# Attention scores from fp32 q and k in 32-row groups, in place of stacks of bf16 parts

## Chip, cores and metric

The kernel runs on one Trainium2 chip, on all eight of its cores. Each core does 2 of the 16 batches and none speaks to another. The metric is the device time in microseconds of the slowest core.

## What is computed

Two blocks with residuals. The first is an attention with 16 heads of 16 columns, whose keys are the rows of x (masked behind a length per batch) plus one own key per query; the second a gated block of moving averages, which the change doesn't touch.

```python
query = seq2 + b_self
key = concatenate([seq1 + b_prev, seq2 + b_self], 1)
value = concatenate([seq1, seq2], 1)
q = (query @ Wq + bq) ; k = (key @ Wk + bk) ; v = (value @ Wv + bv)   # 16 heads of 16
score_prev = where(mask, einsum('bhqd,bhkd->bhqk', q, k[:, :, :l1]) * SCALE, -inf)
score_self = (q * k[:, :, l1:]).sum(-1, keepdims=True) * SCALE
weights = softmax(concatenate([score_prev, score_self], -1))
attn = weights[..., :-1] @ v[:, :, :l1] + weights[..., -1:] * v[:, :, l1:]
x = x + (attn @ Wo + bo)
x = x + second_block(x)    # gates, GELU, causal averages, layer norm
```

Per batch there are 256 queries, 256 keys and 256 columns, so a head's scores are a 256 x 256 matrix with a contraction over 16.

## The kernel before

The order of the work is written out by hand, engine by engine, with a semaphore for each step (`Signal`, `wait`). `B` is 2, `H` 16, `T` and `E` 256, `P` 128, `NB` 2.

*Start.* SyncE's queue loads weights and rows. x, x2 and Wq, Wk, Wv are split in a top and a rest (`cut`, `cut_copy`, `rest`), so that three fast `fp32r` products give q and k to the precision wanted (`split_product`). x carries two more columns with the shift vector, so the product's column `T` gives the bias (`bias_of`). TensorE runs 14 warming matmuls (`keep_warm`), then `q_of(0)`, `k_of(0)`, `ks_of(0)`, `q_of(1)`, `k_of(1)`.

*Stacks.* q and k are cut in three bf16 parts: ScalarE makes the first (`high`, L736) and the middle (`part_copy`, L728), VectorE the remainders (`middle`, L946, `lower`, L952). 24 DMAs (`stack_parts`, L327), 12 to a batch, set six pairs of parts of a head under each other, 96 rows, in `q_stack` and `k_stack`; row 96 holds the mask, rows 97 to 99 minus the row's maximum, again in three parts. So one bf16 matmul with 97 or 100 rows gives scores of a head.

*The loop over heads.* For each of the 32 heads (both batches) TensorE makes the scores with queries down the partitions (`max_scores`, L474), and VectorE takes the maximum over keys (`maximum`, L983). After eight heads `top_parts` splits the maxima, TensorE transposes them (`top_rows`, L483), ScalarE copies and sends them to `q_stack` (`top_copy`). 14 heads later (`LAG`) TensorE makes the scores once more with keys down the partitions (`scores`, L494), ScalarE takes the exponential (`weights`, L773), and after four heads `values` (L507) multiplies with v, four heads at once in the four groups of 32 columns of the array. Between the heads TensorE does quarters of other products (`after_max`) and late stages of batch 0 (`after_score`). The matmuls' fp32 results go to eight banks, and the list `uses` says which result takes which bank and what frees it.

*Tail.* After the loop come the second block of both batches, and batch 1's end of attention.

POOL (GpSimd) makes the rests of the weights, the mask rows (L1320) and later the averages' sums.

## Time and profile before

| | us |
|---|---|
| median of 3 runs (lowest, highest) | 120.58 (120.38, 122.16) |
| the profiled execution's own time | 120.31 |
| span of its slowest core, core 2 | 118.5 |
| TensorE busy in it | 99.9 (84%) |
| VectorE busy | 79.8 (67%) |
| ScalarE busy | 52.4 (44%) |
| GpSimd busy | 46.3 (39%) |

The page shows one execution on the slowest core. A group row tells how long a kind of instruction was busy and what its engine waited for; the chain of waits follows the work that ended last back to the start. PE is TensorE's matmuls, PEld its weight loads, DVE VectorE, ACT ScalarE, POOL GpSimd, SP SyncE. A fp32 matmul stands in the records as two matmuls.

### The profile page before, as it was taken

To read this page: it belongs to the slowest core of one execution; us is meant where nothing else is said; L and a number is where in the kernel's file an instruction comes from. 1 tells how busy PE (TensorE), PEld (TensorE's weight loads), DVE (VectorE), ACT (ScalarE), POOL (GpSimd) and SP (SyncE) were. 2 spreads that over 40 slices of the span, in tenths; PEclk is the share of its full clock that TensorE was granted. 3 is DMA by queue.
4 is the path that set the end of the run, shared out by engine and by line. 5 is a ranking of instruction groups with operands and counts; after the bars stand their busy time and mean duration, and the time that the engine had idled before them with its cause. 6 is when DMAs were issued, how large, how long until landed. Compare 5 with 4: busy or idle time off the path is not lost.

```text
span 118.5 us, 1938 instructions; the slowest of 8 cores (117.0 to 118.5 us)
## 1 busy us (share of the span) xinstructions
PE 99.9 (84%) x674; PEld 73.0 (62%) x674; DVE 79.8 (67%) x187; ACT 52.4 (44%) x106; POOL 46.3 (39%) x66
## 2 busy tenths in 40 slices
PE   5939968589799697999999995979999999899820
PEld 1318958378597463443667482857878978798500
DVE  2556696997978946976398950648984286719581
ACT  4946648730237646687665604574130411020200
POOL 6679564549000300000499300044557836632020
PEclk9995899855999999999999999999999999999999
DMA  2988489899606600000000000000000000000202
GB/s 56 181 272 218 96 251 235 125 276 228 166 9 171 183 10 3 0 4 0 10 0 0 0 0 6 0 0 0 0 3 0 0 8 0 0 0 0 89 0 89
DMA packets 6902, 7.96 MB, mean 67 GB/s; under 512 B 1525, under 2 KB 4871, under 8 KB 6893
## 3 DMA queue, kind: packets, MB, share of 16 engines
q1 hardware_dynamic: 6433, 7.35, 25.3%
q0 software_dynamic: 352, 0.45, 1.5%
q8 instruction: 5, 0.08, 0.3%
q10 hardware_dynamic: 108, 0.05, 0.2%
q14 instruction: 4, 0.03, 0.1%
HBM read 4.04 MB, written 0.52 MB: 39 GB/s over the span
## 4 chain that ended last, share of the span: by engine, by line
PE 46%; DVE 22%; issue 11%; DMA 6%; ACT 5%; POOL 5%; POOLq 1%; SPq 1%; DVEq 0%
PE o_bank L507 7%; PE x_bank L381 5%; PE m_bank L474 5%; PE s_bank L494 5%; DMA x2t<-in_x2t 5%; PE o_bank L381 4%; POOL qk_room L1372 4%; DVE row_max L983 4%; PE m_bank L552 3%; PE x_bank L390 3%; DVE x_rest L932 2%; DMA q_stack<-top_t 2%; DVE qf L1041 2%; PE o_bank L390 2%; PE m_bank L381 2%
## 5 line engine op out<-in xcount | busy, mean ns | idle before, releaser
L983 DVE TENSOR_REDUCE row_max<-m_bank 128x2 f32<-128x512 f32 x32 | 21.1, 688 | 5.2 <-PE m_bank L474 4.8
L773 ACT ACTIVATE probs<-s_bank 128x512 f32<-128x512 f32 x29 | 16.9, 598 | 10.5 <-PE s_bank L494 9.6
L474 PE MATMUL m_bank<-k_stack,q_stack 97*128 97x256 bf16 x64 | 13.6, 298 | 2.8 <-DVE row_max L983 1.9
L494 PE MATMUL s_bank<-q_stack,k_stack 100*128 100x256 bf16 x58 | 10.8, 276 | 1.3 <-ACT probs L773 1.0
L507 PE MATMUL o_bank<-probs,v_ones 128*32 128x256 f32 x128 | 10.0, 390 | 0.7 <-ACT probs L773 0.7
L1363 POOL TENSOR_TENSOR state_in<-far_in,mod_n 128x512 f32<-128x512 f32 (+1 forms) x4 | 4.6, 1165 | 12.5 <-DVE mod_n L1055 12.5
L1372 POOL TENSOR_TENSOR qk_room<-qk_room 128x448 f32<-128x448 f32 (+2 forms) x6 | 5.9, 976 | 7.1 <-DVE qk_room L1084 7.0
L474 PEld LDWEIGHTS m_bank<-k_stack,q_stack 97*128 97x128 bf16 x64 | 5.2, 106 | 5.1 <-DVE row_max L983 3.1
L494 PEld LDWEIGHTS s_bank<-q_stack,k_stack 100*128 100x128 bf16 x58 | 4.2, 99 | 6.3 <-ACT probs L773 2.9
L419 PE MATMUL o_bank<-warm 128*128 128x512 bf16 x20 | 6.7, 502 | 1.4 <-DVE warm L1149 1.4
L1381 POOL TENSOR_SCALAR soma_room<-blend,pow_col 128x256 f32<-128x256 f32 x2 | 0.9, 477 | 17.9 <-DVE blend L1212 17.9
L1372 POOL TENSOR_TENSOR qk_room<-qk_room,v_self 128x384 f32<-128x384 f32 (+3 forms) x8 | 5.9, 744 | 2.7 <-DVE v_self L1084 1.4
L1353 POOL TENSOR_TENSOR self_pv<-v_self,self_p 128x512 f32<-128x512 f32 x2 | 2.1, 1056 | 9.1 <-ACT self_p L764 9.1
L419 PEld LDWEIGHTS o_bank<-warm 128*128 128x128 bf16 x20 | 2.4, 123 | 5.0 <-issue 2.7
L507 PEld LDWEIGHTS o_bank<-probs,v_ones 128*32 128x32 f32 x128 | 2.6, 108 | 3.9 <-issue 2.1
L390 PE MATMUL x_bank<-wv_rest,x_top 128*128 128x256 f32 x12 | 5.0, 414 | 0.0
L1376 POOL TENSOR_TENSOR rstd<-var_eps,minus_half 128x2 f32<-128x2 f32 x2 | 1.4, 710 | 8.7 <-DVE var_eps L1126 8.7
L1041 DVE TENSOR_TENSOR_SCAN qf<-sp_u,x1t 128x256 f32<-128x256 f32 x4 | 3.9, 1025 | 0.0
L1066 DVE SCALAR_TENSOR_TENSOR kf<-qf,x1t 128x512 f32<-128x512 f32 x2 | 1.6, 824 | 3.4 <-ACT qf L820 3.4
L390 PE MATMUL x_bank<-wv_top,x_rest 128*128 128x256 f32 x12 | 3.8, 314 | 0.0
L390 PE MATMUL x_bank<-wv_top,x_top 128*128 128x256 f32 x12 | 3.7, 308 | 0.0
L718 ACT ACTIVATE x_top<-x_bits 128x516 fp32r<-128x516 f32 x4 | 2.5, 634 | 2.6 <-DVE x_bits L927 2.6
(281 smaller groups left out, 272.7 us busy)
## 6 DMA issues: line engine op xcount, KB each, us to landing
q_stack<-qk_room SPq DMA_DIRECT2D x12, 128.0 KB, 4.7
k_stack<-qk_room SPq DMA_DIRECT2D x9, 128.0 KB, 4.2
x2t<-in_x2t SPq DMA_DIRECT2D x2, 258.0 KB, 5.8
xt<-in_xt SPq DMA_DIRECT2D x2, 258.0 KB, 6.4
wg<-in_wg SPq DMA_DIRECT2D x1, 512.0 KB
out<-result SPq DMA_DIRECT2D x2, 256.0 KB, 2.1
k_stack<-qk_room POOLq DMA_DIRECT2D x3, 128.0 KB, 3.4
soma_room<-in_wq SPq DMA_DIRECT2D x1, 256.0 KB, 3.0
```

The lines of the kernel that those rows point to most:

```text
L381: ins = mm(dst, lhs(k), rhs(k), start=(k == (kbs[0] if first is None else first)), stop=(k == (kbs[-1] if last_of is None else last_of)))
L390: last = mm(dst, x(k), y(k), start=(k == 0 and i == 0), stop=(k == NB - 1 and i == 2))
L419: mm(dst[:, :], warm[:, 0:P], warm[:, :], start=True, stop=True)
L474: last = mm(dst[:, T * t:T * t + T], q_stack[b][rows, slot(h), blk(t)], k_stack[b][rows, slot(h), :], start=True, stop=True)
L494: last = mm(dst[:, T * k:T * k + T], k_stack[b][rows, slot(h), blk(k)], q_stack[b][rows, slot(h), :], start=True, stop=True)
L507: last = mm(dst[32 * j:32 * j + 32, T * (g % 2):T * (g % 2) + T], v_ones[b][:, k, h, :], probs[:, h % 8, k, :], start=(k == 0), stop=(k == ...
L552: last = mm(dst[:, T * e:T * e + T], wg[:, k, blk(e)], x1t[b][:, k, :] if k < NB else ctx_t[:, k - NB, :], start=(k == 0), stop=(k == 2 * ...
L773: fn(probs[:, h % 8, :, :], halves(bank_of[f"a{h}", b]), ACT.Exp, scale=SCALE).then_inc(probs_ready.sem, 1)
L983: v.reduce_max(row_max[b][:, :, h], halves(bank_of[f"m{h}", b]), AX.X).then_inc(max_ready.sem, 1)
L1041: last = v.tensor_tensor_scan(ctx_t[:, c, :], sp_u[:, 0:1].to_broadcast([P, T]), x1t[b][:, c, :], 0.0, ALU.mult, ALU.add)
L1363: last = g.tensor_tensor(state_in[:, lo:hi, :], far_in[:, lo:hi, :], mod_n[:, k, :].unsqueeze(1).to_broadcast([P, hi - lo, D]), ALU.mult)
L1372: g.tensor_tensor(rows, rows, near_p[n % len(near_p)][:, :, 0:CH - n], ALU.add).then_inc(near_added.sem, 1)
```

## The change

q and k stay whole in fp32. Heads lie in groups of 32 rows, two heads to a group: `q_par` and `k_par` hold two copies of each block of 128 rows, one with the odd heads' rows zero and one with the even heads'. So a head's score matmul contracts over 32 rows, of which 16 are its own; a free row of the group takes the mask (added into k by POOL, `mask_keys`) and another the maximum. The maxima of four heads are placed in a zeroed tile (`top_place`), transposed by TensorE (`tops`) and added into q by VectorE (`add_top`). The stacks, their DMAs and the bf16 parts go. `LAG` falls from 14 to 7. The max matmuls of head n and the score matmuls of head n - 7 are issued in turn (`scored`). `q_of(1)` and `k_of(1)` move into the loop as quarters; the biases come from products of their own (`bias_products`) ahead of q and k; the mask row's inputs, iota and lengths, are loaded for 128 partitions. The rest of the weights are loaded at once, without a wait on SyncE's queue. POOL clears `top_place` ahead of the first rest.

```diff
-PARTS = ((0, 0), (0, 1), (1, 0), (1, 1), (0, 2), (2, 0))
-MASK_ROW = DH * len(PARTS)
-TOP_ROW = MASK_ROW + 1
-NPARTS = 3
+GROUP = 32
+TILES = 4
+HEADS = H // TILES
+MASK_AT = (DH, 0)
+TOP_AT = (DH + 1, 1)
...
-LAG = 14
-THREE = range(9, 18)
-TX = T + 2
-WARM = 14
+POOL_VALUES, POOL_PLACES, POOL_FAR, POOL_PREPARED = 4, 6, 14, 17
+
+LAG = 7
+WARM, WARM_AGAIN = 14, 3
...
                 ("ks0", 0, o_bank[0], (self_prod_ready, 0, 1)), ("ks1", 0, o_bank[1], (self_prod_ready, 0, 1)),
-                ("q", 1, s_bank[0], (q_ready, 1, 1)), ("self", 0, x_bank[1], (self_score_ready, 0, 1)),
-                ("k", 1, s_bank[1], (k_res_made, 1, 2)), ("ks", 1, o_bank[0], (self_prod_ready, 1, 1)),
-                ("vs", 0, x_bank[0], (v_self_ready, 0, 1)), ("vp", 0, o_bank[1], (v_ready, 0, 1)),
-                ("top0", 0, x_bank[0], (top_t_ready, 0, 1)), ("self", 1, x_bank[0], (self_score_ready, 1, 1)),
-                ("vs", 1, x_bank[1], (v_self_ready, 1, 1)),
-                ("vp", 1, x_bank[1], (v_ready, 1, 1))]
+                ("self", 0, x_bank[1], (self_score_ready, 0, 1)), ("q", 1, o_bank[0], (q_ready, 1, 1)),
+                ("k", 1, o_bank[1], (k_odd_made, 1, 2)), ("vp", 0, x_bank[1], (v_ready, 0, 1)),
+                ("ks", 1, o_bank[1], (self_prod_ready, 1, 1)), ("blend", 0, x_bank[1], (set_up, 0, DVE_NEAR)),
+                ("self", 1, x_bank[1], (self_score_ready, 1, 1)), ("vp", 1, x_bank[1], (v_ready, 1, 1)),
+                ("vs", 0, x_bank[1], (v_self_ready, 0, 1)), ("vs", 1, x_bank[1], (v_self_ready, 1, 1))]
         uses += [(f"m{h}", b, m_bank[h % 2], (max_ready, b, h + 1)) for b in range(B) for h in range(H)]
-        three = s_bank + [x_bank[1]]
...
-        uses += [(f"a{s % H}", s // H, three[s % 3] if s in THREE else s_bank[s % 2], (probs_ready, s // H, s % H + 1))
-                 for s in range(B * H)]
+        uses += [(f"a{h}", b, s_bank[h % 2], (probs_ready, b, h + 1)) for b in range(B) for h in range(H)]
...
+        uses += [(f"top{tl}", b, x_bank[0], (top_added, b, tl + 1)) for b in range(B) for tl in range(TILES)]
...
+        def place(h):
+
+            tile, g = h // HEADS, h % HEADS
+            return slice(GROUP * g, GROUP * g + GROUP), tile % 2, tile // 2
...
-            sp_eng.wait_ge(set_pool, 2)
-            constant_rows(sp_eng, 0)
-            stack_parts(sp_eng, 0, q_part, q_stack, (q_high, q_mid, q_low), q_stacked, 0, (0, 1))
...
+            def scored(n, s):
+
+                if n is not None:
+                    mb, mh = n // H, n % H
+                    m_rows, m_par, m_e = place(mh)
+                    if mh % HEADS == 0:
+                        wait(pe, q_made, mb, mh // HEADS + 1)
+                        wait(pe, k_masked, mb, mh // HEADS + 1)
+                    m_dst = bank(f"m{mh}", mb)
+                if s is not None:
+                    b, h = s // H, s % H
+                    rows, par, e = place(h)
+                    if h % HEADS == 0:
+                        wait(pe, top_added, b, h // HEADS + 1)
+                    dst = bank(f"a{h}", b)
+                for i in range(NB):
+                    if n is not None:
+                        last_m = mm(m_dst[:, T * i:T * i + T], q_par[mb][m_rows, m_par, m_e, blk(i)],
+                                    k_par[mb][m_rows, m_par, m_e, :], start=True, stop=True)
+                        if i == NB - 1:
+                            last_m.then_inc(pe_max.sem, 1)
+                    if s is not None:
+                        last_s = mm(dst[:, T * i:T * i + T], k_par[b][rows, par, e, blk(i)], q_par[b][rows, par, e, :],
+                                    start=True, stop=True)
+                        if i == NB - 1:
+                            last_s.then_inc(pe_score.sem, 1)
+
+            def tops(b, tile):
+
+                wait(pe, top_placed, b, tile + 1)
+                dst = bank(f"top{tile}", b)
                 for t in range(NB):
-                    last = mm(dst[:, T * t:T * t + T], q_stack[b][rows, slot(h), blk(t)], k_stack[b][rows, slot(h), :],
-                              start=True, stop=True)
-                last.then_inc(pe_max.sem, 1)
-
-            def top_rows(b, e):
-
-                wait(pe, top_chain, b, 6 * e + 6)
-                dst = bank(f"top{e}", b)
-                for t in range(NB):
-                    last = tr(dst[0:NPARTS * H // 2, P // 2 * t:P // 2 * t + P // 2].bitcast(BF16),
-                              top_part[b][:, t, e, :, :].rearrange("p r h -> p (r h)"), ident_b[:, :])
+                    last = tr(dst[:, blk(t)], top_place[b][:, t, tile, :], ident[:, :])
...
-            def scores(b, h):
-
-                if h % 8 == 0:
-                    pe.wait_ge(max_stacked[h // 8][b], 16)
-                dst = bank(f"a{h}", b)
-                rows = slice(0, TOP_ROW + NPARTS)
-                for k in range(NB):
-                    last = mm(dst[:, T * k:T * k + T], k_stack[b][rows, slot(h), blk(k)], q_stack[b][rows, slot(h), :],
...
+            bias_products(m_bank[0], wq, lambda k: col("b_self", k), q_bias_product)
+            pe.wait_ge(x2_cut[0], 1)
+            for _ in range(WARM_AGAIN):
+                keep_warm(o_bank[1])
...
-            after_max = {**quarters(0, ks_of, 1), **quarters(4, vs_of, 0), **quarters(8, vp_of, 0),
-                         **quarters(12, vs_of, 1), **quarters(18, vp_of, 1)}
-            after_score = {5: [lambda: top_rows(0, 1)], 12: [lambda: top_rows(1, 0)],
-                           20: [lambda: top_rows(1, 1)], 21: [blend_rows], 22: [lambda: sums_natural(0)],
-                           23: [output_bias], 25: [lambda: attended(0)], 27: [lambda: attention_out(0)],
-                           29: [lambda: hidden(0)], 30: [lambda: input_gate(0)]}
+            after_max = {**quarters(0, q_of, 1), **quarters(4, k_of, 1), **quarters(8, vp_of, 0),
+                         **quarters(12, ks_of, 1), **quarters(18, vp_of, 1), **quarters(22, vs_of, 0),
+                         **quarters(26, vs_of, 1)}
+            in_slot = {1: lambda: self_of(0), 8: values_split, 16: blend_rows, 17: lambda: self_of(1),
+                       32: lambda: sums_natural(0), 34: output_bias, 35: lambda: attended(0),
+                       36: lambda: attention_out(0), 37: lambda: hidden(0), 38: lambda: input_gate(0)}
             for n in range(B * H + LAG):
-                if n >= LAG:
-                    s = n - LAG
-                    scores(s // H, s % H)
-                if n < B * H:
-                    max_scores(n // H, n % H)
-                    if n == 4:
-                        pe.wait_ge(wv_copied, 1)
-                        pe.wait_ge(wv_rested, 1)
-                    if n in after_max:
-                        product_of, b, ns, ks = after_max[n]
-                        product_of(b, ns, ks)
-                    if n == 9:
-                        top_rows(0, 0)
-                    if n == 12:
-                        self_of(1)
-                if n >= LAG:
-                    if s >= 5 and s % 4 in (1, 2):
-                        values((s // 4 - 1) // 4, (s // 4 - 1) % 4, s % 4 - 1)
-                    for stage in after_score.get(s, ()):
-                        stage()
+                s = n - LAG
+                scored(n if n < B * H else None, s if s >= 0 else None)
+                if n > HEADS and n % HEADS == 1 and n < B * H + HEADS:
+                    tops((n // HEADS - 1) // TILES, (n // HEADS - 1) % TILES)
+                if n in in_slot:
+                    in_slot[n]()
+                if n in after_max:
+                    product_of, b, ns, ks = after_max[n]
+                    product_of(b, ns, ks)
+                if s >= 5 and s % 4 in (1, 2):
+                    values((s // 4 - 1) // 4, (s // 4 - 1) % 4, s % 4 - 1)
...
+            def queries(b, e):
+
+                if b == 0 and e == 0:
+                    act.wait_ge(q_biases, 3)
+                wait(act, pe_q, b, e + 1 if b == 0 else NB)
+                for par in range(2):
+                    fn(q_par[b][:, par, e, :], block_of("q", b, e), ACT.Identity, bias=bias_q2[:, e, par:par + 1],
+                       scale=col("own", par)).then_inc(q_made.sem, 1)
+
+            def even_keys(b, es=range(NB)):
+
+                if b == 0 and 0 in es:
+                    act.wait_ge(k_biases, 4)
                 for e in es:
-                    if b == 0:
-                        act.wait_ge(biases_made, e + 1 + (NB if name == "k" else 0))
-                    wait(act, made, b, e + 1 if b == 0 else NB)
-                    fn(part[b][0][:, e, :], block_of(name, b, e), ACT.Identity, bias=bias[:, e:e + 1])\
-                        .then_inc(done.sem, 1)
+                    wait(act, pe_k, b, e + 1 if b == 0 else NB)
+                    fn(k_par[b][:, 0, e, :], block_of("k", b, e), ACT.Identity, bias=bias_k2[:, e, 0:1],
+                       scale=col("own", 0)).then_inc(k_even_made.sem, 1)
...
+                if h == 0:
+                    even_keys(1)
...
+                if h == 15:
                     key_values(1)
...
+                    self_values(0)
+                if h == 7:
+                    self_values(1)
...
+            self_weights(1)
...
+                    v.tensor_scalar(k_par[b][:, 1, e, :], block_of("k", b, e), col("own", 1), bias_k2[:, e, 1:2],
+                                    ALU.mult, ALU.add).then_inc(k_odd_made.sem, 1)
...
+            def place_top(b, tile):
+
+                hs = slice(HEADS * tile, HEADS * tile + HEADS)
+                wait(dve, max_ready, b, HEADS * tile + HEADS)
+                wait(dve, self_score_ready, b, 1)
+                v.tensor_tensor(top_at(b, tile), row_max[b][:, :, hs], self_score[b][:, :, hs], ALU.max)\
+                    .then_inc(top_placed.sem, 1)
+
+            def add_top(b, tile):
+
+                par, e = tile % 2, tile // 2
+                wait(dve, pe_top, b, tile + 1)
+                v.tensor_tensor(q_par[b][:, par, e, :], q_par[b][:, par, e, :], bank_of[f"top{tile}", b][:, 0:T], ALU.add)\
+                    .then_inc(top_added.sem, 1)
...
             for n in range(B * H):
                 maximum(n // H, n % H)
+                if n == 0:
+                    self_products(0)
                 if n == 1:
-                    middle_k(1)
+                    second_cut()
+                if n == 2:
+                    second_rest()
+                if n == 3:
+                    value_cut()
                 if n == 5:
+                    blend_maximum()
+                if n == 9:
+                    blend_softmax()
+                if n == 8:
+                    odd_keys(1)
+                if n == 16:
                     self_products(1)
-                if n % 8 == 7:
-                    top_parts(n // H, n % H // 8, 0)
-                if n % 8 == 0 and n:
-                    top_parts((n - 1) // H, (n - 1) % H // 8, 1)
-            top_parts(1, 1, 1)
-            blend_rows()
+                    blend_rows()
+                if n == 17:
+                    self_differences(0)
+                if n % HEADS == HEADS - 1:
+                    place_top(n // H, n % H // HEADS)
+                if n >= HEADS and n % HEADS == 0:
+                    tile = n // HEADS - 1
+                    add_top(tile // TILES, tile % TILES)
+            add_top(1, TILES - 1)
+            self_differences(1)
...
+            def mask_keys(b, tile):
+
+                par, e = tile % 2, tile // 2
+                if par:
+                    wait(pool, k_odd_made, b, e + 1)
+                else:
+                    wait(pool, k_even_made, b, e + 1)
+                rows = k_par[b][:, par, e, :]
+                g.tensor_tensor(rows, rows, key_mask[b][:, par, :], ALU.add).then_inc(k_masked.sem, 1)
+
+            def masks(b):
+                for par in range(2):
+                    step(g.tensor_scalar(key_mask[b][:, par, :], iota_k[:, :], lens[:, b:b + 1], col("masked", par),
+                                         ALU.is_ge, ALU.mult))
...
+            masks(0)
+            for tile in range(TILES):
+                mask_keys(0, tile)
...
```

## Rows read from the trace of the kernel before

**Rows 1.** Spans and granted clock of the cores

```profile
core 2: 118.5 us, clock 0.956
```

**Rows 2.** Windows view of core 2: the three stages, then a stretch at lower clock

```profile
core 2: us, PE busy (x) PEld busy (x) DVE busy (x) ACT busy (x) POOL busy (x), PEclk, DMA share, GB/s
0.00:21.50 21.50, 15.73 (x82) 11.40 (x82) 13.37 (x39) 13.84 (x28) 13.51 (x26) 0.92 0.78 190
21.50:73.30 51.80, 46.78 (x382) 30.78 (x382) 38.84 (x85) 27.12 (x55) 15.02 (x20) 0.93 0.27 64
73.30:118.50 45.20, 37.37 (x210) 30.77 (x210) 27.61 (x64) 11.44 (x25) 17.72 (x20) 1.00 0.03 12
...
22.70:29.70 7.00, 5.76 (x28) 4.75 (x27) 6.26 (x12) 2.15 (x5) 5.25 (x6) 0.51 1.01 226
```

**Rows 3.** Page, groups: line engine op xcount | busy us, mean ns | idle before

```profile
L983 DVE TENSOR_REDUCE row_max<-m_bank 128x2 f32<-128x512 f32 x32 | 21.1, 688 | 5.2 <-PE m_bank L474 4.8
L773 ACT ACTIVATE probs<-s_bank 128x512 f32<-128x512 f32 x29 | 16.9, 598 | 10.5 <-PE s_bank L494 9.6
```

**Rows 4.** Chain of waits in order of time: start us, us, what

```profile
33.57 0.35 PE o_bank L390 x3
...
34.51 0.79 PE x_bank L458 x8
...
46.40 0.22 PE m_bank L474 x2
46.62 0.57 PE o_bank L507 x8
47.18 0.32 PE s_bank L494 x2
...
62.92 1.73 PE x_bank L381 x8
...
67.59 3.65 PE m_bank L552 x16
...
73.94 1.09 PE s_bank L517 x8
...
103.90 1.73 PE s_bank L594 x16
```

**Rows 5.** Waits of TensorE from 21.5 to 73.3: total us, times, longest; three of six

```profile
PE m_bank L474 <- DVE row_max L983: 1.9, 2, 1.2
PE s_bank L494 <- ACT probs L773: 1.0, 3, 0.5
...
PE s_bank L494 <- DMA q_stack<-top_t: 0.3, 1, 0.3
```

**Rows 6.** Groups by shape, columns as in rows 3

```profile
L977 DVE SCALAR_TENSOR_TENSOR self_prod<-o_bank,bias_ks,qf 128x256 f32<-128x256 f32 x4 | 1.7, 477 | 0.0
...
L1320 POOL TENSOR_SCALAR mask_rows<-iota_k,lens 2x256 bf16<-2x256 f32 x1 | 1.6, 1617 | 0.1
...
L1372 POOL TENSOR_TENSOR qk_room<-qk_room 128x256 f32<-128x256 f32 x2 | 1.5, 728 | 2.9 <-DVE qk_room L1084 2.9
...
L1306 POOL MEMSET v_ones<- 128x512 f32 x2 | 1.1, 527 | 0.1
...
L381 PE MATMUL x_bank<-cols,wo 128*128 128x1 f32 x8 | 1.0, 240 | 0.0
...
L1016 DVE TENSOR_TENSOR qk_room<-m_bank,self_pv 128x256 f32<-128x256 f32 x2 | 0.8, 416 | 0.0
```

**Rows 7.** Timeline in order of time, from q of batch 0 on: start us, us, what

```profile
8.60 0.36 PE L390 MATMUL x_bank<-x_rest,wq_top 128*128 128x258 f32 x1 [1.90 <-DVE x_rest L932]
...
8.83 1.30 POOL L1312 TENSOR_TENSOR wk_rest<-mixed,o_t 128x512 fp32r<-128x512 f32 x1 [0.73 <-DVE o_t L927]
...
14.66 0.28 PE L390 MATMUL o_bank<-x_top,wk_top 128*128 128x258 f32 x1
...
21.58 0.38 PE L474 MATMUL m_bank<-k_stack,q_stack 97*128 97x256 bf16 x2 [0.73 <-DMA q_stack<-qk_room]
```

More of the change, by code:

```diff
@@ L305, in build @@
         LOADED_REST = 16 * len(loads_rest)
-        def same_rows(eng, stack, row, src, done):
-            n = src.shape[0]
-            eng.dma_start(stack[row:row + n, :, :], src.unsqueeze(1).to_broadcast([n, H, T])).then_inc(done, 16)
-        def constant_rows(eng, b):
-            same_rows(eng, q_stack[b], MASK_ROW, one_row[:, :], stack_consts[b])
-            same_rows(eng, k_stack[b], TOP_ROW, minus_rows[:, :], stack_consts[b])
-        def masked_rows(eng, b):
-            same_rows(eng, k_stack[b], MASK_ROW, mask_rows[b:b + 1, :], mask_stacked[b])
-        def stack_parts(eng, b, part, stack, ready, done, side, parts=range(NPARTS)):
-            for n in parts:
-                wait(eng, ready[n], b, 1 if n else NB)
-                for at, pairs in enumerate(PARTS):
-                    if pairs[side] == n:
-                        eng.dma_start(stack[b][at:MASK_ROW:len(PARTS), :, :], part[b][n]).then_inc(done[b], 16)
         @block.sync
@@ L1308, in _ @@
             assert done[0] == POOL_VALUES
+            for b in range(B):
+                step(g.memset(top_place[b][:, :, :, :], 0.0))
+            assert done[0] == POOL_PLACES
             def rest(dst, whole, bits, after, done_):
@@ L1340, in _ @@
             assert done[0] == POOL_FAR
-            lower(k_part, k_res, k_mid, k_low)
+            for tile in range(TILES):
+                mask_keys(1, tile)
             pool.wait_ge(set_act, ACT_EXP)
@@ L1442 @@
     cols[:, COLS["bn2"]] = np.tile(a["condB_bn2"], P // D)
+    at = np.arange(P) % GROUP
+    for par in range(2):
+        cols[:, COLS["own"] + par] = at // DH == par
+        cols[:, COLS["one"] + par] = at == MASK_AT[par]
+        cols[:, COLS["minus"] + par] = np.where(at == TOP_AT[par], -1.0, 0.0)
+        cols[:, COLS["masked"] + par] = np.where(at == MASK_AT[par], MASKED, 0.0)
     tau = a["condB_tauraws"]
```

367 lines of the change are left out of this document (140 added, 227 removed).

## Prediction

> **What bounds the kernel now.** I read the spans of the cores first: core 2 is the slowest, 118.5 us [rows 1]. This execution took 120.3 us, 1.8 more than its span and 0.3 under the median of the runs (120.58), so I count differences on the span and add them to 120.3. Next the busy time by stage. The program has three stages: up to 21.5 us (weights and inputs split, q and k, stacks), 21.5 to 73.3 (the loop over the 32 heads of both batches, TensorE's `for n in range(B * H + LAG)` and the last `values`), and a tail of 45.2 us. In the loop TensorE is busy 46.8 of 51.8 us, VectorE 38.8, ScalarE 27.1 [rows 2]: TensorE bounds it. VectorE's 32 maxima (688 ns each) and ScalarE's 29 of 32 exponentials (598 ns) [rows 3] lie beside it.
>
> The chain of waits in order of time gives TensorE's unit prices at full clock [rows 4]: two score matmuls of bf16 0.22 us; the same just after a `values` call 0.32 us, so a change of the array's shape costs about 0.11; a quarter product (3 records) 0.35; a `values` call, four fp32 matmuls in four column groups, 0.57; a whole fp32 matmul of 256 columns is two records, 8 records 1.73, so 0.433 us each; a fp32 transpose 0.136 (8 in 1.09); `self_of` 0.79; `input_gate` 3.65.
>
> The loop adds up from these: 64 maximum matmuls 7.0, 64 score matmuls 9.3 (32 pairs of 0.22 and 21 changes of shape of 0.11, after 16 `values` and 5 later stages), 16 `values` 9.1, 20 quarters 7.0, `top_rows` 0.8, `self_of(1)` 0.8, blend 0.3, and the late work 8.9 (8 transposes 1.1, `output_bias` 1.0 [rows 6], 4 transposes 0.55, `attention_out` 1.73, `hidden` 4 x 0.216, gate 3.65). That is 43.2. From 22.7 to 29.7 the granted clock was 0.51, its lower level of 1.2 GHz, with 5.8 us busy: some 3.3 us lost [rows 2]. The six kinds of wait on TensorE sum to 5.4 (1.9, 1.0, 0.8, 0.7, 0.7, 0.3; the first two and the last in [rows 5]). 43.2 + 3.3 + 5.4 = 51.9 against 51.8: the prices hold.
>
> **The change, part by part.**
>
> Removed: the bf16 parts, the 24 stack DMAs and the constant, mask and maximum rows, `top_copy` with its DMA. On VectorE that is `middle`, `lower` and `top_parts`; VectorE isn't the bound, so they are worth what they held up: the first maximum matmul ran at 21.58, while TensorE had finished q, k and ks of batch 0 at 14.9 [rows 7].
>
> The new start. POOL is now the last link. Before, `wk_rest` ran to 10.1 [rows 7]. Three new bias instructions of 0.18 ahead of VectorE's `wk` cut make that 10.7. Then the lengths (0.4) and two `masks` on 128 partitions; the nearest row is `mask_rows`, 1.62 us with the same two operations and the same 256 columns, the other bound a plain 128x256 operation of POOL at 0.73 [rows 6]. I take 1.62, as the operations are the same: 14.3. One `mask_keys` of 128x256 (0.73 [rows 6]) gives 15.1, a semaphore 15.2. The iota load grows from 2 KB to 128 KB and goes ahead of the first x2t: at the stage's 190 GB/s [rows 2] at most 0.7, I take 0.5. Start 15.7; TensorE's own work keeps it from being under 14.9. The new `top_place` memsets (2 x 1.05, from 0.53 for 512 elements [rows 6]) end at about 6.3 and are hidden by the wait for x2t until `q_of(0)` starts at 8.6 [rows 7]. The two bias products lie in TensorE's idle time before that. So the loop starts 5.9 us earlier, but 8 quarters of q(1) and k(1) move into it.
>
> The scores. A maximum head is now two fp32 matmuls on 32 rows, and so is a score head. Both matmuls of a head are in one row group, so they follow each other: 2 x 0.433 = 0.87 us. The maximum of head n and the score of head n-7 are in neighbouring row groups and interleaved, so they can run side by side. No row here shows row groups; the nearest is `values`: four column groups in 0.57 where one after the other they would take 1.73. So I let the pair share its time: 0.87 per step. Both ends: no sharing, 1.73; or, if the 32-row form were as cheap as bf16, 0.22. There are 39 steps (7 maxima alone, 25 with both, 7 scores alone): 33.8 us, against 16.3 before for all.
>
> Shape changes: each step is entered from another shape (39) and left into a quarter in 28 of them: 67 x 0.11 = 7.4 (bounds 0 and, at the 0.14 by which a `values` call exceeds 0.433, 9.4).
>
> The rest of TensorE's loop: 28 quarters 9.8; `values` 9.1; `tops` 8 x 0.27 = 2.2; `self_of` twice 1.6; blend 0.3; late work 8.9. With scores and changes: 73.1.
>
> New waits, read from the queues. Step 0: `q_of(1)` writes the bank of ks0, freed by `self_products(0)`, which is behind `maximum(0)` on VectorE: 0.69 + 0.96 [rows 3, 6], 1.6 us, and `m1` is queued behind it. Step 22: `vs_of(0)` needs the bank that `key_values(1)` frees, behind the exponential of head 15: 0.6 + 0.6. Step 26: `vs_of(1)` waits for `weights(1, 3)`, `sums(0, 1)`, `self_values(0)`: 1.8. Step 36: `attention_out(0)` for `weights(1, 13)` and `attention_t(0)`: 1.2. Sum 5.8, with the next maxima behind each; the old 5.4 go. Half clock: the idle at step 0 is about as long as the 1.2 us the first maxima waited [rows 5], but fewer gaps precede it, so I take 2.0 (between 0 and 3.3).
>
> `add_top` (128x256, eight, from PSUM; nearest row 0.42 [rows 6]) replaces top copy and DMA; with LAG 7 it has three steps of about 1.8 us: hidden. VectorE had 38.8 in the loop [rows 2]; `add_top`, `place_top`, `odd_keys` and the cuts and blend that move in add about 9.7, `middle` and `top_parts` took about 6.5: 42 us. ScalarE's 27.1 grow by four or five. Both are hidden beside 81. `self_weights(1)` moves behind the last exponential; POOL's product (1.06 us) then lies beside the last `values` and `sums` (1.1 + 0.6): nothing. The tail stays at 45.2.
>
> Sum: 15.7 + 73.1 + 5.8 + 2.0 = 96.6 against 73.3, so +23.3, and 120.3 + 23.3 = **143.6 us**.
>
> **The rivals.**
>
> *Row groups do not share.* For: no row shows them sharing. Against: column groups do. The 25 double steps cost 0.87 more: +21.7, 165 us.
>
> *Weight loads show.* In each group the loads stand between the matmul records instead of beside them. A 128-column fp32 load costs 0.108 us where loads set the pace (16 records in 1.73 [rows 4]); four loads per head and step make +0.43, x 39 = +16.8: 160 us. Against it: in full-array fp32 streams, 0.216 per record is the matmul's time alone, so the load is hidden there. The Trainium skill (TensorE: Matmul & The Clock Gate, The mechanism) states that a weight load overlaps with matmuls in flight only where its row group differs; by that the sum would be 160. The full-array rows do not bear it out, so it gets a small chance.
>
> *The clock.* TensorE could sink to 1.2 GHz (0.51 in the last of [rows 2]) and stay there through the loop of 32-row matmuls; 73 us of work would double: over 200 us. For: the clock fell at 22.7, after gaps of TensorE. Against: it held 1.00 through all of the tail [rows 2].
>
> *Not slower.* One mechanism: a 32-row fp32 matmul takes far less than 0.433, as bf16 did. The loop breaks even where a step costs 0.87 - 23.3 / 39 = 0.27 us; at 0.22 the kernel ends at 118. Against: `values` shows that a fp32 matmul with a quarter of the weight columns still streams its two records, 0.57 for four side by side [rows 4].
>
> **How the numbers follow.** Likeliest case 0.67, its own range 134 to 153 (changes of shape at 0, -7.4; waits and clock 2 less; or changes dearer by 2, waits by 3, an imperfect sharing of 0.1 per double step). No sharing 0.12, weight loads 0.10, low clock 0.05, cheap 32-row matmuls 0.06. The range reaches to the weight-load case above and takes in partial sharing, 130 to 161; some 2 in 10 lie outside. Changes of over 2% are about what a measurement can tell. Faster 0.03 and same 0.03 come from the cheap case; slower 0.94.
>
> **What would show it.** Right: groups of 32-row fp32 matmuls, 256 records (128 matmuls); maxima's and scores' records starting within some ns of each other; double steps of about 0.9 us; TensorE over 90% busy from about 16 to 96 us; VectorE waiting for TensorE's maxima rather than the reverse; the same 45 us tail. Wrong: double steps near 1.7 (no sharing) or 1.3 (loads), a low granted clock inside the loop, a loop that starts after 18 us, or VectorE and ScalarE filling the loop.

## The result, and the profile after

The changed kernel takes 203.33 us (203.21 to 208.89 over four runs) against 120.59 us (120.38 to 122.16): 1.68 times as long, 95% interval 1.667 to 1.695. The forecast of 143.6 us (130 to 161) had the direction and missed the size by 60 us. In some runs of this chip the cores of one die run a few per cent slower; the times and ratios below are those without it, or differ from them by about 1% at most.

The mean granted clock of the cores is the first thing to read. It was 0.956 on core 2 before [rows 1]; core 0 is now the slowest.

```profile
core: us from the first to the last instruction, mean granted TensorE clock
core 0: 201.4 us, clock 0.673
```

On the page of core 0, where a digit of `PEclk` is the clock in tenths of full speed over a fortieth of the span, TensorE is busy all through and at half clock from 19 us to 148:

```profile
PE 184.5 (92%) x828; PEld 122.7 (61%) x829; DVE 78.7 (39%) x182; ACT 52.5 (26%) x102; POOL 50.7 (25%) x68
...
PE   7886999999999999997996999999799889998980
...
PEclk9998555555555555555555555555579999999998
```

The windows view of core 0, cut where the clock changes and where the loop ends, answers to [rows 2]:

```profile
core 0: us, PE busy (x) PEld busy (x) DVE busy (x) ACT busy (x) POOL busy (x), PEclk, DMA share, GB/s
0.00:18.70 18.70, 13.69 (x77) 9.35 (x77) 11.21 (x28) 11.00 (x19) 14.91 (x24) 1.00 0.76 220
18.70:148.40 129.70, 125.62 (x492) 77.62 (x493) 36.78 (x85) 28.68 (x55) 17.13 (x24) 0.50 0.00 1
148.40:156.60 8.20, 8.10 (x52) 5.03 (x50) 3.21 (x6) 1.35 (x4) 1.06 (x1) 1.00 0.00 0
156.60:201.40 44.80, 37.10 (x209) 30.69 (x210) 27.46 (x64) 11.44 (x25) 17.63 (x20) 0.98 0.03 13
```

For 129.7 us the granted clock is 0.50, the lower level of 1.2 GHz, with TensorE busy 125.6 of them: idle time doesn't keep it low. The other seven cores also stand at 0.50 to 0.52 in every 10 us from 20 to 120. The tail takes 44.8 us, as before [rows 2]. So the loop's end went from 73.3 to 156.6 us and holds the whole loss.

The groups that answer to [rows 3], from the lines view:

```profile
L437 PE MATMUL m_bank<-k_par,q_par 32*128 32x256 f32 x128 | 64.9, 659 | 0.4 <-POOL k_par L1283 0.4
...
L923 DVE TENSOR_REDUCE row_max<-m_bank 128x2 f32<-128x512 f32 x32 | 22.1, 692 | 55.9 <-PE m_bank L437 55.9
L721 ACT ACTIVATE probs<-s_bank 128x512 f32<-128x512 f32 x32 | 19.1, 598 | 88.3 <-PE s_bank L442 88.3
```

VectorE's maxima and ScalarE's exponentials cost what they did, but now wait 55.9 and 88.3 us for TensorE's results. One double step of the loop, from the timeline of TensorE on core 0 (start, duration):

```profile
82.13 0.79 PE L437 MATMUL m_bank<-k_par,q_par 32*128 32x256 f32 x1
82.14 0.79 PE L442 MATMUL s_bank<-q_par,k_par 32*128 32x256 f32 x1
82.72 0.63 PE L437 MATMUL m_bank<-k_par,q_par 32*128 32x256 f32 x1
82.73 0.63 PE L442 MATMUL s_bank<-q_par,k_par 32*128 32x256 f32 x1
...
84.14 0.58 PE L338 MATMUL x_bank<-wv_rest,x_top 128*128 128x256 f32 x1
```

The maximum's and the score's records start 0.01 us apart: the two row groups do work side by side. After the first, which takes 0.59, they follow each other every 0.43 us, twice the 0.216 that a record takes at full clock [rows 4: 1.73 for eight]. So the step is what the forecast drew, played at half speed: 2.01 us from 82.13 to 84.14.

### The profile page after: what moved, and what is told of

Same layout as the page of the kernel before. It is cut to its first block, busy times and chain, and to the rows that moved or that the text cites. A ratio compares the mean times of both kernels' runs of the same rounds, so it can differ in the third digit from the quotient of the medians.

```text
span 201.4 us, 2251 instructions; the slowest of 8 cores (196.8 to 201.4 us)
## 1 busy us (share of the span) xinstructions
PE 184.5 (92%) x828; PEld 122.7 (61%) x829; DVE 78.7 (39%) x182; ACT 52.5 (26%) x102; POOL 50.7 (25%) x68
## 4 chain that ended last, share of the span: by engine, by line
PE 82%; POOL 6%; issue 6%; DVE 2%; ACT 2%; POOLq 0%; DVEq 0%; ACTq 0%
PE m_bank L437 30%; PE o_bank L464 7%; PE x_bank L338 7%; PE s_bank L442 7%; PE o_bank L338 5%; PE x_bank L329 5%; PE x_bank L452 2%; PE o_bank L329 2%; PE m_bank L329 2%; PE m_bank L509 2%; PE o_bank L509 2%; PE x_bank L416 2%; PE s_bank L329 1%; POOL key_mask L1287 1%; POOL top_place L1265 1%
## 5 line engine op out<-in xcount | busy, mean ns | idle before, releaser
L437 PE MATMUL m_bank<-k_par,q_par 32*128 32x256 f32 x128 | 64.9, 659 | 0.4 <-POOL k_par L1283 0.4
L442 PE MATMUL s_bank<-q_par,k_par 32*128 32x256 f32 x128 | 63.3, 655 | 0.0
L437 PEld LDWEIGHTS m_bank<-k_par,q_par 32*128 32x128 f32 x128 | 36.8, 316 | 18.6 <-issue 7.3
L923 DVE TENSOR_REDUCE row_max<-m_bank 128x2 f32<-128x512 f32 x32 | 22.1, 692 | 55.9 <-PE m_bank L437 55.9
L721 ACT ACTIVATE probs<-s_bank 128x512 f32<-128x512 f32 x32 | 19.1, 598 | 88.3 <-PE s_bank L442 88.3
L442 PEld LDWEIGHTS s_bank<-q_par,k_par 32*128 32x128 f32 x128 | 35.9, 313 | 4.3 <-issue 2.8
L464 PE MATMUL o_bank<-probs,v_ones 128*32 128x256 f32 x128 | 15.8, 588 | 0.0
L940 DVE TENSOR_TENSOR q_par<-q_par,x_bank 128x256 f32<-128x256 f32 x8 | 3.4, 422 | 28.7 <-PE x_bank L452 28.7
L338 PE MATMUL x_bank<-wv_rest,x_top 128*128 128x256 f32 x16 | 9.2, 577 | 2.9 <-ACT v_self L697 1.7
L338 PEld LDWEIGHTS x_bank<-wv_rest,x_top 128*128 128x128 f32 x16 | 4.8, 300 | 10.9 <-issue 6.5
L1283 POOL TENSOR_TENSOR k_par<-k_par,key_mask 128x256 f32<-128x256 f32 x8 | 6.0, 779 | 11.7 <-ACT k_par L692 9.8
L338 PE MATMUL x_bank<-wv_top,x_top 128*128 128x256 f32 x16 | 6.6, 415 | 0.0
```

Of the source, the lines that this page charges most:

```text
L338: last = mm(dst, x(k), y(k), start=(k == 0 and i == 0), stop=(k == NB - 1 and i == 2))
L437: last_m = mm(m_dst[:, T * i:T * i + T], q_par[mb][m_rows, m_par, m_e, blk(i)], k_par[mb][m_rows, m_par, m_e, :], start=True, stop=True)
L442: last_s = mm(dst[:, T * i:T * i + T], k_par[b][rows, par, e, blk(i)], q_par[b][rows, par, e, :], start=True, stop=True)
L464: last = mm(dst[32 * j:32 * j + 32, T * (g % 2):T * (g % 2) + T], v_ones[b][:, k, h, :], probs[:, h % 8, k, :], start=(k == 0), stop=(k == ...
L721: fn(probs[:, h % 8, :, :], halves(bank_of[f"a{h}", b]), ACT.Exp, scale=SCALE).then_inc(probs_ready.sem, 1)
L923: v.reduce_max(row_max[b][:, :, h], halves(bank_of[f"m{h}", b]), AX.X).then_inc(max_ready.sem, 1)
```

## The experiments

My theory after these rows (A): the clock falls, and stays down, because most of TensorE's work is on 32 of the array's 128 rows, however busy the engine looks. The rivals: (B) the gap after the first maximum lets it fall, as gaps seemed to do before [rows 2]; (C) fp32 does it, or two row groups at once, or the order in which the matmuls alternate.

**1. Only the rows, in the kernel before.** Same bf16 stacks, same counts, same columns, but 32 rows in place of 97 and 100.

```diff
-                rows = slice(0, MASK_ROW + 1)
+                rows = slice(0, 32)
...
-                rows = slice(0, TOP_ROW + NPARTS)
+                rows = slice(0, 32)
...
-... ACT.Exp, scale=SCALE)
+... ACT.Exp, scale=SCALE * 1e-3)
```

> The kernel before, its bf16 score matmuls cut to the first 32 rows of the stacks (of 97 and 100), so both score products leave out most of their contraction; the exponentials' scale is 1e-3 of its value to keep them finite. Instruction counts, sizes and waits stay. Theory A (matmuls on 32 rows of the array do not hold the clock at 2.4 GHz): the granted clock falls to 0.5 for a part of the loop; all of the 128 matmuls are short (0.11 us), and full-row work lies between them, so it could also recover: 121 to 150 us. Theory B (it is fp32 in 32 rows, or the order of the work, and not the row count): the clock is as in the kernel before, 120 to 122 us.

It took 150.1 us against 121.5. The windows view of core 4, the slowest:

```profile
22.80:94.50 71.70, 71.44 (x322) 37.26 (x322) 33.65 (x75) 24.21 (x47) 13.82 (x20) 0.50 0.17 44
```

Half clock from the first maxima to 94.5 us, in the late work of 128 rows shortly before the loop's end at 103.1, with TensorE busy 71.44 of 71.70 us. On the other cores the clock came back between 82 and 95 us. There is no fp32 score matmul here and no second row group, so fewer rows alone are enough to keep it down, against (C); and next to nothing was idle while it stayed down, against (B).

**2. All rows, in the changed kernel.** The other direction: each score matmul runs over all 128 rows, so nothing can share.

```diff
-            return slice(GROUP * g, GROUP * g + GROUP), tile % 2, tile // 2
+            return slice(0, P), tile % 2, tile // 2
```

> The changed kernel with each score matmul over all 128 rows of q_par and k_par instead of 32 (so a head's scores sum over eight heads; exponentials' scale 1e-3). The two matmuls of a step can then not run side by side: a double step costs 1.73 us of fp32 at full clock instead of 0.87. Theory A (32 rows): the clock holds 1.0, and the time is 143.6 + 21.7 = 165 us or a little less, faster than 203 although TensorE has 25 x 0.87 us more to do. Theory B (the gap at step 0, or the loop's other order, lowers it): the clock stays 0.5 and the time grows by 2 x 21.7 to about 245 us.

162.8 us: more work for the array, one matmul after the other, and 40 us faster than the changed kernel. The lines view of core 6, the slowest:

```profile
L437 PE MATMUL m_bank<-k_par,q_par 128*128 128x256 f32 x128 | 41.0, 414 | 0.4 <-POOL k_par L1283 0.4
```

The windows view of the same core gives the loop up to 100 us:

```profile
19.00:100.00 81.00, 78.16 (x453) 63.62 (x452) 30.93 (x68) 25.57 (x50) 14.06 (x20) 0.94 0.00 1
```

The mean of a record fell from 659 to 414 ns and the clock is 0.94; the mean clocks over the cores were 0.959 (this one) to 1.000. What (B) says is seen here too, but it is short: on this core the clock fell to 0.50 at about 18 us, with the idle time of step 0, and was back at 1.00 before 30 us. With 32 rows the same fall lasted to 148 us.

**3. Half the rows each.** 64-row halves: a maximum or a score alone works on 64 rows, both together on 128.

```diff
-            return slice(GROUP * g, GROUP * g + GROUP), tile % 2, tile // 2
+            return slice(64 * (g % 2), 64 * (g % 2) + 64), tile % 2, tile // 2
```

> The changed kernel with each score matmul over 64 rows, the lower half for even heads and the upper for odd ones (a head's scores sum over its neighbours; exponentials' scale 1e-3). Head n and head n-7 have different parity, so the pair still can run side by side. Theory A: with 64 + 64 rows in double steps the clock recovers at least there, 145 to 175 us; if 64 rows do not suffice, about 203. Theory B: 203 us, clock as in the changed kernel.

164.8 us. This one kernel shows both sides. Windows view of core 0, cut where the clock changes: steps with maxima alone (the first double step, at 38.73, is still in this stretch), then the double steps to 89 us, and scores alone behind them, in which the clock fell at 96.5.

```profile
18.00:41.90 23.90, 23.75 (x68) 16.13 (x70) 6.99 (x16) 5.38 (x14) 5.31 (x5) 0.50 0.00 1
41.90:96.50 54.60, 51.69 (x403) 33.52 (x404) 26.43 (x63) 20.94 (x38) 9.68 (x16) 1.00 0.00 1
96.50:106.70 10.20, 9.03 (x28) 5.14 (x27) 3.63 (x8) 2.17 (x4) 2.79 (x4) 0.50 0.01 2
```

At half clock TensorE was busy 23.75 of 23.90 us, at full clock 51.69 of 54.60. So it isn't how busy the engine looks. In the double steps the two halves work together. A step of them at full clock, on the timeline of core 0:

```profile
60.94 0.48 PE L437 MATMUL m_bank<-k_par,q_par 64*128 64x256 f32 x1
60.95 0.48 PE L442 MATMUL s_bank<-q_par,k_par 64*128 64x256 f32 x1
61.26 0.38 PE L437 MATMUL m_bank<-k_par,q_par 64*128 64x256 f32 x1
...
62.01 0.39 PE L338 MATMUL x_bank<-wv_rest,x_top 128*128 128x256 f32 x1
...
62.56 0.48 PE L437 MATMUL m_bank<-k_par,q_par 64*128 64x256 f32 x1
```

62.01 - 60.94 = 1.07 us: the forecast's 0.87 for the step and its two changes of shape (0.22) come to 1.09. But the quarter behind it takes 62.56 - 62.01 = 0.55 where the forecast has 0.35: a change of shape costs about 0.1 on both of its sides. From one step to the next with a quarter between it is 1.62 us, for 1.44 in the forecast.

**4. Fill the gap.** If (B) held, eight warm matmuls (`keep_warm`, 128 rows, 512 columns of bf16) in the idle time after the first maximum would save the clock.

```diff
+                if n == 0:
+                    for _ in range(8):
+                        keep_warm(m_bank[1])
```

> The changed kernel with eight full-row warming matmuls (128x512 bf16) into a bank that is free then, between the first maximum matmuls and q_of(1), where TensorE idled 1.66 us. Theory B (the idle at step 0 lowers the clock, which then does not come back): the clock holds and the time is about 143 us. Theory A (32-row work lowers it anyway): the fall comes one step later, time 200 to 203 us.

205.1 us, no better than without. On core 0 TensorE was busy without a break from 18.2 us on, and the clock fell all the same, at 22.6 us in place of 18.7, and stayed low as long. From its page:

```profile
PEclk9999755555555555555555555555556999999996
```

In this kernel the gap has a say in when the clock falls, not in whether it does. (B) is out as the cause of the long half clock.

**5. More rows' work between the steps.** Two full-row warm matmuls after each of the first 31 steps, later four.

```diff
+                if n + 1 < B * H:
+                    for _ in range(2):
+                        keep_warm(bank(f"m{(n + 1) % H}", (n + 1) // H))
```

> The changed kernel with two full-row warming matmuls (128x512 bf16, 0.213 us each at full clock, 0.43 at half) in each of the first 31 steps, into the bank that the next maximum takes. More work on TensorE, nothing taken away. If full-row work beside the 32-row matmuls holds the clock at 1.0: 143.6 + 31 x 0.43 = about 157 us, faster than 203 by adding work. If the clock stays at 0.5: 203 + 31 x 0.85 = about 230 us.

191.9 us, between the two forecasts. The windows view of core 0 tells why:

```profile
18.90:70.10 51.20, 51.20 (x175) 31.15 (x174) 13.78 (x31) 10.50 (x22) 7.36 (x8) 0.50 0.00 1
70.10:117.80 47.70, 45.87 (x352) 27.67 (x344) 18.13 (x44) 15.65 (x29) 6.85 (x12) 1.00 0.01 1
117.80:128.10 10.30, 9.13 (x25) 6.49 (x25) 3.55 (x8) 2.45 (x5) 2.79 (x4) 0.50 0.00 1
```

The clock was at half while TensorE was busy without a break, came back in the double steps, held, and fell again in the unfilled steps of scores alone. On the other cores it came back between 65 and 81 us. I had expected it either to hold from the start or never to return.

> The changed kernel with four extra full-row bf16 matmuls (128 rows, 512 columns, into a maximum bank that is free) after each of the first 31 score steps, where the run before had two. With two the clock stayed at half until 65 to 81 us, came back, and held to about 118 us. Theory A (what lets the clock fall and keeps it low is that most of TensorE's work is over 32 rows; more full-row work brings it back earlier): it returns before 50 us, and the time is the full-clock sum, 143.6 us of the prediction, plus 31 x 4 x 0.22 = 27, so 171 us, plus half of what time is still spent at 0.5, at most 15: 171 to 186 us, although twice as much work is added. Theory B (the clock came back by itself, whatever fills the steps): it returns as late as with two, and the time is 192 plus 62 more of them at 0.22 to 0.43 us: 206 to 219 us.

With four per step: 185.4 us, 6.5 us less although it adds 62 more matmuls. The windows view of core 5:

```profile
15.00:107.00 92.00, 89.85 (x596) 53.82 (x596) 35.06 (x81) 26.81 (x53) 17.91 (x26) 1.00 0.04 13
107.00:127.00 20.00, 18.82 (x76) 11.23 (x80) 7.45 (x15) 3.48 (x7) 3.85 (x5) 0.66 0.01 1
```

Full clock through 92 us of the loop, in the very steps that stood at 0.50. Core 5 is the fastest (172.5 us), but the other seven were at 0.99 to 1.00 from 40 to 107 us as well. Here the forecast's sum can be estimated. The loop ended at 127.5 us. Of that, 124 warm matmuls at 0.216 are 26.8 us, of which about 2.9 lay in waits (0.97, 1.00 and 0.97 of the three at steps 0, 22 and 26 that they shortened). The mean of 0.66 over the last 20 us is 13.6 us at half clock, 1.2 of them a wait, so half clock cost (13.6 - 1.2) / 2 = 6.2. That leaves 127.5 - 26.8 + 2.9 - 6.2 = 97.4 us. The forecast's loop end without its term for the half clock was 94.6. Core 0 of run 3, whose loop ended at 114.9 with 32.8 busy us at half clock, gives 98.5 in the same way. Halving the 125.6 busy us of the changed kernel's own half-clock stretch gives 93.8, but its steps aren't quite halved by the clock: from step to step with a quarter between, it is 2.95 us at half clock and 1.62 at full. With 97.4, the 44.8 us tail and the 1.8 us around the span, the changed kernel would take about 144 us at full clock. It takes 203.3, so the clock costs about 59; by the other two figures 58 to 63.

**6. The order of issue.** Two of the maximum, then two of the score, instead of alternating.

```diff
                             last_m.then_inc(pe_max.sem, 1)
+                for i in range(NB):
                     if s is not None:
```

> The changed kernel with a step's four matmuls in the order maximum, maximum, score, score in place of maximum, score, maximum, score. If two row groups share the time only because they are issued in turn: at the half clock of this kernel a double step grows from 2.0 to about 3.1 to 3.7 us, as only the neighbours in the middle can overlap; 25 double steps: 203 + 27 to 43 = 230 to 246 us. If row groups shared nothing in the changed kernel: 203 us, no change.

203.36 us, as the changed kernel: my expectation that sharing needs the alternation was wrong. The timeline of core 2:

```profile
82.18 0.79 PE L437 MATMUL m_bank<-k_par,q_par 32*128 32x256 f32 x1
82.19 0.79 PE L443 MATMUL s_bank<-q_par,k_par 32*128 32x256 f32 x1
...
84.19 0.58 PE L338 MATMUL x_bank<-wv_rest,x_top 128*128 128x256 f32 x1
```

The first score record starts 0.01 us after the first maximum record, though a second maximum matmul was issued ahead of it, and the step takes 2.01 us as before. The time alone would also fit the second half of my expectation, that row groups share nothing; but a step holds eight records of 0.43 us, 3.4 us one after the other, and takes 2.01. The row groups overlap over more than the next instruction.

**7. fp32 or rows, in the changed layout.** q and k in bf16, everything else as changed.

```diff
-        q_par, k_par = each("q_par", [P, 2, NB, T]), each("k_par", [P, 2, NB, T])
+        q_par, k_par = each("q_par", [P, 2, NB, T], BF16), each("k_par", [P, 2, NB, T], BF16)
```

> The changed kernel with q and k held in bf16 rather than fp32 (one pass instead of four columns' worth of work, so the scores are coarse; nothing else differs): the 32-row maxima and scores, two row groups at once, as they are. Theory A (few rows, whatever the type): the clock stays near half during the score loop, and the span falls only by the passes: 39 steps x (1.72 - 0.43) us at half clock = 50 us less than 203, so 145 to 158 us. Theory B (it is fp32 in few rows that lets the clock fall): granted clock near 1.0 in the loop, 143.6 - 39 x (0.87 - 0.22) = 118 us, 115 to 124 us.

146.7 us, in the range of few rows, far from the 118 of fp32 as the cause. On core 3 the windows view has half clock for most of the loop, with two short returns:

```profile
18.10:42.00 23.90, 23.90 (x111) 14.04 (x109) 13.69 (x31) 10.33 (x22) 8.01 (x9) 0.50 0.02 7
42.00:48.80 6.80, 5.39 (x54) 2.97 (x50) 5.81 (x13) 3.14 (x6) 2.13 (x3) 1.00 0.00 0
48.90:65.90 17.00, 15.79 (x92) 8.18 (x92) 6.32 (x12) 5.87 (x11) 0.00 (x0) 0.50 0.01 1
```

With shorter score matmuls the full-row quarters and `values` are a larger share of a step, which agrees with (A): the clock came back now and then, where with fp32 it never did on core 0.

**8. Four row groups at once.** Two maxima and two scores in a step, so that all 128 rows work while the kernel stays correct.

```diff
-LAG = 7
+LAG = 6
...
-                scored(n if n < B * H else None, s if s >= 0 else None)
+                if n % 2 == 0:
+                    scored([m for m in (n, n + 1) if m < B * H], [m for m in (s, s + 1) if m >= 0])
...
-                    if n is not None:
-                        last_m = mm(m_dst[:, T * i:T * i + T], q_par[mb][m_rows, m_par, m_e, blk(i)],
...
+                    for dst, lhs, rhs, done in jobs:
+                        last = mm(dst[:, T * i:T * i + T], lhs[:, blk(i)], rhs, start=True, stop=True)
```

> The changed kernel in steps of two heads: the maxima of heads n, n+1 and the scores of heads n-6, n-5 (LAG 6 for 7), so that the four lie in the four row groups, issued in turn; the late work one step earlier. A double step of two heads costs 0.87 in place of 1.73 and has all 128 rows at work. If the clock needs rows at work: 1.0 from some 10 steps on, and by the prediction's prices 143.6 - 18 = 125 us, up to 135 with the thin first steps at half clock. If 32-row matmuls are never counted: clock 0.5, 203 - 33 = 170 us.

151.0 us over the runs, 1.25 times the kernel before (1.234 to 1.266), 52 us less than the changed kernel and more than the 125 to 135 I had given. The windows view of core 2, the fastest, whose first step of four began at 29.0 us, after maxima alone (two row groups):

```profile
19.20:32.90 13.70, 12.46 (x57) 9.09 (x57) 5.77 (x13) 5.14 (x14) 4.11 (x4) 0.50 0.01 2
32.90:53.30 20.40, 14.21 (x156) 9.64 (x160) 11.54 (x29) 8.27 (x16) 4.94 (x7) 1.00 0.00 1
```

The first half-clock stretch of core 6, the slowest, and its waits:

```profile
17.50:48.20 30.70, 26.02 (x138) 19.09 (x139) 13.01 (x31) 9.92 (x22) 8.57 (x11) 0.50 0.02 7
```

```profile
PE m_bank L439 <- DVE row_max L920: 4.9, 7, 0.8
PE m_bank L439 <- ACT probs L718: 2.6, 2, 1.7
```

With four groups at work the clock came back and mostly held: on core 2 after one step of four, on core 6 only after four of them (the first at 30.2 us, the return at 48.2), and both had shorter spells at 0.50 later (mean clock 0.92 from 53.3 to 96 us on core 2, 0.88 from 48.2 to 104.4 on core 6). The loop is fast enough for VectorE's maxima to hold up TensorE again. On core 2 half clock covers 20.5 us of the loop; halved, that is 10 us off a span of 140.7, so at full clock it would be about 132 us. My 125 lacked the waits on VectorE and ScalarE above, 7.5 us. The rest of the miss is the clock: I had allowed 10 us for a start at half clock, and on core 6 half clock covers 44 us of the loop, which costs up to 22. Even at full clock the kernel stays above 120.6.

**9. The kernel before, with its spell filled.** Thirteen warm matmuls around the first maximum of the kernel before: four ahead of `self_of(0)`, five behind it, four behind the first maximum.

> The kernel before with 13 full-row warming matmuls (128x512 bf16) in TensorE's gaps between k_of(1) and the second maximum (4 before self_of(0), 5 behind it, 4 behind the first maximum). If the 7 us at 0.5 in the kernel before come from those gaps: the clock holds, 3 us less: 117 to 118.5 us, ratio 0.975. If the clock falls anyway or the fillings delay the work by as much as they save: 120 to 122 us.

120.05 against 120.82 us, ratio 0.994 (0.990 to 0.997). The loop now runs at full clock on all eight cores, where [rows 2] has 0.93; core 0 of it:

```profile
21.50:73.30 51.80, 46.19 (x395) 30.12 (x394) 38.21 (x83) 28.00 (x55) 15.03 (x20) 1.00 0.25 63
```

So the short spell of the kernel before did hang on its gaps. The span of core 0 is 116.9 us. But the slowest, core 5 with 119.0, had half clock at the start, from 8.4 to 15.2 us, and its first maximum ran at 23.62 instead of 21.58 [rows 7]. Its k began so:

```profile
12.23 0.55 PE L390 MATMUL s_bank<-x_rest,wk_top 128*128 128x258 f32 x1 [0.27 <-DVE x_rest L939]
```

So I added five more warm matmuls at the very start.

> The kernel before with the thirteen extra warm matmuls around the first maximum (0.9937 of the time before, when alone) and five more at the very start, in the wait for the first x, where three of the eight cores fell to half clock for 3.4 to 6.8 us from about 8.5 us on, the slowest core among them. Theory A (that spell on the slowest cores is what was left): no core below 1.0 before the end, the slowest span falls by 1.7 to 3 us to 116 to 117.3 us, ratio 0.970 to 0.985. Theory B (the start is bound by the transfers, and the lost clock was covered): the ratio stays at 0.99 to 1.00.

120.6 against 120.82, 0.996 (0.993 to 1.000), no gain on the thirteen alone. No core fell below 1.0 before the end of its tail, but the slowest was 119.0 us again. On its timeline:

```profile
8.85 0.36 PE L390 MATMUL x_bank<-x_rest,wq_top 128*128 128x258 f32 x1 [0.58 <-DVE x_rest L939]
...
11.65 0.36 PE L390 MATMUL s_bank<-x_rest,wk_top 128*128 128x258 f32 x1 [1.14 <-DVE x_rest L939]
```

A faster q waits longer for the next split (1.14 us, for 0.27 above). TensorE came to `self_of(0)` 1.6 us earlier than on core 5 of the run before (20.09 for 21.73), but the first maximum ran at 23.39, for 23.62, after 1.25 us in which the trace shows nothing that it waited for. So the lost clock was covered; by what at that last point stays open. I have no version that beats the kernel before by 2%.

## Why the prediction was right and wrong

**The start: right, with the masks put too dear.** The loop starts at 15.35 us (forecast 15.7). The chain of waits of core 0, in order of time:

```profile
9.61 1.51 POOL wk_rest L1270
...
11.82 1.25 POOL key_mask L1287
13.17 1.23 POOL key_mask L1287
14.47 0.75 POOL k_par L1283
15.35 1.11 PE m_bank L437 x4
```

POOL is the last link, as said. `wk_rest` ended at 11.1, which is the forecast's 10.7 with its 0.5 for the iota load. The lengths took 0.7 for 0.4, and a mask 1.25 us where I took 1.62 from the 2-row `mask_rows` [rows 6]; the masking of k took 0.75 for 0.73.

**The score step: right, its changes of shape too small.** Row groups share (0.01 us apart), and a record takes 0.216 at full clock. A change of shape costs about 0.2 in all and not 0.11, as the 0.32 against 0.22 of [rows 4] shows only the side behind the change; with 28 quarters that is 3 to 5 us, and the 97.4 or 98.5 estimated above (93.8 at the low end) stand against 94.6 in the forecast. The rival of no sharing (165) is out. So is that of showing weight loads (160): in the last row above the first head's maximum works alone, in one row group, and its four records take 1.11 us at full clock, where with four loads of 0.108 between them they would take about 1.3. In the double steps the records of a head follow at 0.43 us at half clock, the matmul's time alone. The Trainium skill (TensorE: Matmul & The Clock Gate, The mechanism) has the load overlap only where the row group differs; the records of this case differ from that, and they decide.

**The waits: right.** TensorE waited 1.66 us at step 0 (forecast 1.6), 1.2 at step 22 (1.2), 1.7 at step 26 (1.8) and 1.2 at step 36 (1.2). Rows of its waits, core 0:

```profile
PE x_bank L338 <- ACT v_self L697: 1.7, 1, 1.7
PE o_bank L338 <- DVE self_prod L917: 1.7, 1, 1.7
...
PE x_bank L338 <- ACT v_ones L702: 1.2, 1, 1.2
PE x_bank L329 <- ACT qk_room L731: 1.2, 1, 1.2
```

**The other engines and the tail: right.** Between 21.5 and 156.6 VectorE was busy 39.2 us (forecast 42) and ScalarE 30.0 (31 to 32), both far under TensorE's 130.9; the tail took 44.8 for 45.2.

**The half clock: wrong, and nearly the whole miss.** The step that failed is the term "Half clock: ... I take 2.0 (between 0 and 3.3)". It came to about 59 us (58 to 63 by the estimates of run 5): the loop ended at 156.6 where it would have at about 97.4 at full clock. The bound of 3.3 came from the spell of before [rows 2], for which I held TensorE's gaps responsible, so I priced one gap. For the kernel before that was right (run 9), but in the changed kernel the clock falls with the gap filled too (run 4). What kept it down is the work itself: with 32 rows it stayed at half for most of the loop (runs 1 and 7); with 128 at work it came back and mostly held (runs 2, 8 and the double steps of 3), and full-row work between the steps brought it back or held it (run 5 and its stronger form). How soon it comes back differs from core to core (33 to 48 us on the two cores of run 8), and no run here explains that.

The case was among the rivals, at 0.05 and "over 200 us", and 203.3 came. Two things made it too small. The evidence against it, full clock through the tail [rows 2], came mostly from matmuls over 96 or 128 rows; it said nothing on 32. And no matmul of before worked on fewer than 64 rows, and those on 64 or 65 were 2.6 us in the tail, so the clock was an unknown of this change just as sharing was, with an end 60 us away. It belonged in the range as one of its bounds, or beside it with a chance like those of the other two.

**The not-slower rival: out.** In the strong form of run 5, 32-row fp32 records follow each other every 0.21 to 0.22 us at full clock, no less than full ones (0.216).

## What to carry to other kernels

Count a plan of small-row matmuls twice, at full and at half clock, before trusting the sum: here a layout whose work adds up to about 144 us at full clock ran in 203, because the steps kept 32 or 64 of the 128 rows at work. Read the granted clock next to the busy share, stretch by stretch, as a TensorE that is busy throughout can still be at 0.50; and when a price for the clock is taken from a spell elsewhere in the trace, ask what kind of matmuls ran in it. Where few rows can't be avoided, put groups side by side until the whole array works: with the shorter steps and the clock together, that gave back 52 of the 83 us here.

## What the runs showed of the hardware

- In these runs the granted clock followed how many of the array's rows worked, not only how busy the engine was: 0.50 for 71.7 us with 71.44 busy in bf16 over 32 rows (run 1), 1.00 with 51.69 of 54.60 busy over 64 + 64 rows (run 3). It was not set by the step alone: with two warm matmuls per step the same double steps ran at 0.50 before 70 us and at 1.00 after (run 5), and on core 6 of run 8 four steps over all four groups ran at 0.50 before it came back.
- Matmuls in different row groups run side by side even where another of the first group was issued between them (run 6, 2.01 us per step in both orders).
- A value between the two levels appeared for long in one run alone, that with four warm matmuls per step. After the loop six cores were granted 0.81 for up to 61 us, cores 4 and 5 were at 1.00 (core 4 from 128 to 172 us). The windows view of core 3:

```profile
121.20:182.60 61.40, 54.96 (x271) 42.21 (x270) 31.91 (x72) 12.77 (x28) 18.50 (x21) 0.81 0.02 9
```

The Trainium skill (TensorE: Matmul & The Clock Gate, Part 1) tells of a limit on current at 13/16 of the clock once three cores of a die run dense matmuls, which is 0.8125 and agrees with the row's 0.81. By the page it takes the whole die, and here the trace differs: cores 6 and 7 were at 0.81 or less from 130 to 165 us, while cores 4 and 5 of the same die were at 1.00 for nearly all of it. That it was this limit is argued from the number, and no run tested it.
